# A transformer kernel on one core: first-phase summary in fp16 pairs, layer-norm rows on ScalarE, expert weights on GpSimd, new orders of the tail

### What does this kernel compute?

```python
def _L1_xattn_ref(query, kv, Wq, Wg, bg, Wkv, Wo):
    q = query @ Wq.T
    gate = jax.nn.sigmoid(query @ Wg.T + bg)
    k, v = jnp.split(kv @ Wkv.T, 2, axis=-1)
    ...
    q, k = _feature_map(q), _feature_map(k)      # where(x > 0, x + 1, exp(x))
    kv_summary = jnp.einsum('bhsd,bhse->bhde', k, v)
    k_sum = k.sum(axis=-2)
    z = 1.0 / (jnp.einsum('bhld,bhd->bhl', q, k_sum)[..., None] + EPS)
    attn = jnp.einsum('bhld,bhde->bhle', q, kv_summary) * z
    return attn * gate @ Wo.T
# _L1_ffn_ref, per expert e of the 8 (top 2 of each token, scores normalised):
    h = up * jax.nn.silu(gate)
    out_rows = out_rows + jnp.where(m, h, 0) @ expert_down[e]
    out = out.at[token_slots].add(out_rows * scores_sorted[:, None])
# the four parts
x = x + _L0_xattn_ref(_layernorm(x), ctx_2048, ...)
x = x + _L0_ffn_ref(_layernorm(x), ...)
x = x + _L1_xattn_ref(_layernorm(x), ctx_2048, ...)
x = x + _L1_ffn_ref(_layernorm(x), ...)
```

### What does the change do?

- Opening: the summary is three fp16 products (keys and values split in two parts each) in place of one fp32 product. Steps take two context tiles at a time, four PSUM banks and three buffers of the split operands, and TensorE's loop runs the summary two pairs behind the projection. The exponential and the relu of the feature map are on ScalarE, the sum on VectorE, the fp16 splits of the keys on GpSimd. x is loaded after the first weight stage, and its normalising, turning and splitting sit inside the first steps. The loops are written out.
- Tail: GpSimd makes each row's scale and shift, ScalarE applies them. The gate's bias is added by two fp16 products in place of one fp32 product. GpSimd multiplies the silu rows by the routing weights, and VectorE multiplies the result by the up rows in one product. The four lists have new orders (not shown; `rs` and `sw` are GpSimd's new stages, `nm` moved to ScalarE's list).
- The last group of attention issues the ternary splits of the weights after the rows' output scaling.

The core of the diff:

```diff
+            def norm(n, hf, p):
+                act.wait_ge(tl[f"rs{n}"], nth(f"rs{n}", hf, p))
+                for j in (2 * p, 2 * p + 1):
+                    t = hf * 4 + j
+                    last = act.activation(xn4[hf][:, j, :], x_tile(hf, j), ACT.Identity, scale=rstd[:, t:t + 1],
+                                          bias=shift[:, t:t + 1])
+                last.then_inc(tl[f"nm{n}"], 1)
...
-            def norm(n, hf, p):
+            def row_scales(n, hf, p):
                 at = slice(hf * 4 + 2 * p, hf * 4 + 2 * p + 2)
                 pool.wait_ge(tl[f"st{n}"], nth(f"st{n}", hf, p))
                 step(pool.tensor_tensor(rstd[:, at], mv[:, at, 1], eps_ln[:, at], ALU.add))
                 step(pool.tensor_tensor(rstd[:, at], rstd[:, at], mhalf[:, at], ALU.pow))
-                for j in (2 * p, 2 * p + 1):
-                    t = hf * 4 + j
-                    last = pool.tensor_scalar(xn4[hf][:, j, :], x_tile(hf, j), mv[:, t, 0:1], rstd[:, t:t + 1],
-                                              ALU.subtract, ALU.mult)
-                last.then_inc(tl[f"nm{n}"], 1)
+                step(pool.tensor_tensor(shift[:, at], mv[:, at, 0], rstd[:, at], ALU.mult))
+                pool.tensor_tensor(shift[:, at], shift[:, at], minus[:, at], ALU.mult).then_inc(tl[f"rs{n}"], 1)
...
+            def weigh(hf, j):
+                pool.wait_ge(tl["ch"], nth("ch", hf, 0))
+                pool.wait_ge(tl["si1"], nth("si1", hf, j))
+                s = sil[hf][:, j % 2, :].rearrange("p (e n) -> p e n", e=NE)
+                pool.tensor_tensor(s, s, pb[hf][:, j, :].unsqueeze(2).broadcast_to([P, NE, P]), ALU.mult)\
+                    .then_inc(tl["sw"], 1)
...
             def experts(hf, j):
-                dve.wait_ge(tl["ch"], nth("ch", hf, 0))
-                dve.wait_ge(tl["si1"], nth("si1", hf, j))
+                dve.wait_ge(tl["sw"], nth("sw", hf, j))
                 dve.wait_ge(tl["up1"], nth("up1", hf, j))
                 up = wide(hf, 2)
-                for e in range(NE):
-                    last = dve.scalar_tensor_tensor(hh[hf][:, j, e * P:(e + 1) * P], up[:, e * P:(e + 1) * P],
-                                                    pb[hf][:, j, e:e + 1], sil[hf][:, j % 2, e * P:(e + 1) * P],
-                                                    ALU.mult, ALU.mult)
-                last.then_inc(tl["mu"], 1)
+                dve.tensor_tensor(hh[hf][:, j, :], up, sil[hf][:, j % 2, :], ALU.mult).then_inc(tl["mu"], 1)
...
-                    mm(o, ones[0:1, :], bgs[:, :], start=True, stop=False)
+                    mm(o, ones16[:, :], bg_h[:, :], start=True, stop=False)
+                    mm(o, ones16[:, :], bg_l[:, :], start=False, stop=False)
...
-            sp.dma_start(xs[:, :].rearrange("p (t d) -> p t d", t=TILES),
-                         x.rearrange("(t p) d -> p t d", p=P)).then_inc(in_x, 16)
             for i, (parts, n, scale, hi, lo) in enumerate(loads):
+                if i == 1:
+                    sp.dma_start(xs[:, :].rearrange("p (t d) -> p t d", t=TILES),
+                                 x.rearrange("(t p) d -> p t d", p=P)).then_inc(in_x, 16)
...
-            def l1_summary(b, n, par, nrows, first, final):
-                pe.wait_ge(l1_k, n + 1)
-                for c in range(DC):
-                    last = mm(PS[:, (TB, OB)[b % 2] + c, 0:129], kf_s[0:nrows, par, c * P:(c + 1) * P],
-                              vf_s[0:nrows, par, c, :], start=first, stop=final)
+            def l1_summary(n):
+                b, t, slot = n // L1_STEPS, n % L1_STEPS, n % 3
+                m, rows = l1_shape(n)
+                if t == 0:
+                    wait(pe, l1_R, b - 1)
+                    if b == 1:
+                        pe.wait_ge(ln_lo, 4)
+                pe.wait_ge(l1_vl, n + 1)
+                pe.wait_ge(l1_lo, n + 1)
+                for j in range(m):
+                    for c in range(DC):
+                        o = PS[:, (TB, OB)[b % 2] + c, :]
+                        fh, fl = (f[0:rows, slot, j, c * P:(c + 1) * P] for f in (f_h, f_l))
+                        mm(o[:, 0:129], fh, w_vh[0:rows, slot, j, c, :], start=t + j == 0, stop=False)
+                        mm(o[:, 0:128], fh, w_vl[0:rows, slot, j, c, :], start=False, stop=False)
+                        last = mm(o[:, 0:129], fl, w_vh[0:rows, slot, j, c, :], start=False, stop=t == L1_STEPS - 1)
                 last.then_inc(l1_sum, 1)
 
-            def l1_last(b, t):
-
-                l1_summary(b, b * CT + t, (b + t) % 2, P, False, t == CT - 1)
-
-            pe.wait_ge(ln_lo, 4)
-            for b in range(B):
-                n = b * CT
-                p0, p1 = b % 2, (b + 1) % 2
-
-                pe.wait_ge(set_lo, FIRST if b == 0 else FIRST + 4 * (b - 1) + 2)
-                l1_proj(b, n, p0, CREM, (CT - 1) * P)
-                if b:
-                    l1_last(b - 1, CT - 2)
-                l1_proj(b, n + 1, p1, P, 0)
-                if b:
-                    l1_last(b - 1, CT - 1)
-                l1_proj(b, n + 2, p0, P, P)
-                wait(pe, l1_R, b - 1)
-                l1_summary(b, n, p0, CREM, True, False)
-                with pe.Fori(0, (CT - 3) // 2) as i:
-                    l1_proj(b, n + i * 2 + 3, p1, P, i * (2 * P) + 2 * P)
-                    l1_summary(b, n + i * 2 + 1, p1, P, False, False)
-                    l1_proj(b, n + i * 2 + 4, p0, P, i * (2 * P) + 3 * P)
-                    l1_summary(b, n + i * 2 + 2, p0, P, False, False)
-            l1_last(B - 1, CT - 2)
-            l1_last(B - 1, CT - 1)
+            pe.wait_ge(in_const, 16)
+            for n in range(L1_ALL + 2):
+                if n < L1_ALL:
+                    l1_proj(n)
+                if LN_AT <= n < LN_AT + 4:
+                    turn_x(n - LN_AT)
+                if n >= 2:
+                    l1_summary(n - 2)
...
-            def l1_step(n, par, nrows):
+                copy(xT_h[:, c, half * BANK:(half + 1) * BANK], PS[:, OB + k % 2, :]).then_inc(ln_hi, 1)
+
+            def l1_step(n):
+                m, rows = l1_shape(n)
+                b0 = n % 2 * 2
                 act.wait_ge(l1_mm, n + 1)
-                wait(act, l1_k, n - 1)
-                copy(k_s[0:nrows, par, :], PS[0:nrows, SB + par, 0:256], 1 / WS).then_inc(l1_copy, 1)
-                act.wait_ge(l1_min, n + 1)
-                act.activation(ex_s[0:nrows, par, :], ex_s[0:nrows, par, :], ACT.Exp).then_inc(l1_exp, 1)
+                wait(act, l1_phi, n - 1)
+                k = PS[0:rows, b0:b0 + m, 0:256]
+                act.activation(ex_s[0:rows, n % 2, 0:m, :], k, ACT.Exp, bias=lnws[0:rows, :], scale=1 / WS)
+                act.activation(re_s[0:rows, n % 2, 0:m, :], k, ACT.Relu).then_inc(l1_relu, 1)
+                wait(act, l1_sum, n - 2)
+                copy(w_vh[0:rows, n % 3, 0:m, :, 0:P],
+                     PS[0:rows, b0:b0 + m, 256:512].rearrange("p j (c e) -> p j c e", c=DC), 1 / WS).then_inc(l1_vh, 1)
 
             act.wait_ge(made_const, 1)
-            l1_walk(act, l1_step, set_hi_part)
+            for n in range(L1_ALL):
+                l1_step(n)
+                if LN_AT <= n < LN_AT + 4:
+                    x_hi(n - LN_AT)
+                for i in l1_load(n):
+                    set_hi_part(i)
...
+            def l1_step(n):
+                m, rows = l1_shape(n)
+                b0 = n % 2 * 2
+                dve.wait_ge(l1_relu, n + 1)
+                wait(dve, l1_lo, n - 1)
+                dve.scalar_tensor_tensor(f_s[0:rows, n % 2, 0:m, :], ex_s[0:rows, n % 2, 0:m, :], WS,
+                                         re_s[0:rows, n % 2, 0:m, :], ALU.min, ALU.add).then_inc(l1_phi, 1)
+                dve.wait_ge(l1_vh, n + 1)
+                wait(dve, l1_sum, n - 2)
+                dve.scalar_tensor_tensor(w_vl[0:rows, n % 3, 0:m, :, :],
+                                         PS[0:rows, b0:b0 + m, 256:512].rearrange("p j (c e) -> p j c e", c=DC), 1 / WS,
+                                         w_vh[0:rows, n % 3, 0:m, :, 0:P], ALU.mult, ALU.subtract).then_inc(l1_vl, 1)
...
+            def l1_step(n):
+                m, rows = l1_shape(n)
+                pool.wait_ge(l1_phi, n + 1)
+                wait(pool, l1_sum, n - 2)
+                f, hi, lo = f_s[0:rows, n % 2, 0:m, :], f_h[0:rows, n % 3, 0:m, :], f_l[0:rows, n % 3, 0:m, :]
+                pool.tensor_copy(hi, f).then_inc(l1_hi, 1)
+                pool.wait_ge(l1_hi, n + 1)
+                pool.tensor_tensor(lo, f, hi, ALU.subtract).then_inc(l1_lo, 1)
```

More of the change, by code:

```diff
@@ L115 @@
[L115 to L119, removed]
@@ L139 @@
 SLOTS = 2
+L1_STEPS = (CT + 1) // 2
+L1_ALL = B * L1_STEPS
+L1_LOADS = {0: 0, 2: 1, 3: 2, 5: 3}
+LN_AT = 2
 def width(lt):
@@ L277, in build @@
         bgs = sb("bgs", [1, D], F32)
+        bg_h = sb("bg_h", [1, D], F16)
+        bg_l = sb("bg_l", [1, D], F16)
+        ones16 = sb("ones16", [1, P], F16)
         ident16 = sb("ident16", [P, P], F16)
```

(80 more changed lines are left out.)

173 lines of the change are left out of this document (89 added, 84 removed).

### What does the profiler show before the change?

One profiled execution on the slowest core, in us unless ns is written; L12 is line 12 of the kernel. 1 busy time (PEld: TensorE's weight loads), 2 busy tenths in 40 slices (PEclk: granted clock), 3 DMA queues, 4 the chain that ended last, 5 costly groups with the idle time before them and its releaser, 6 DMA issues.

```text
span 1353.6 us, 30595 instructions
## 1 busy us (share of the span) xinstructions
PE 1215.0 (90%) x11443; PEld 914.0 (68%) x11443; DVE 1021.0 (75%) x2067; ACT 823.1 (61%) x1916; POOL 761.6 (56%) x964
## 2 busy tenths in 40 slices
PE   3888789999999999999999999999999556778898
PEld 2555467877777777877778777777777444455557
DVE  5777678788878887878788788877888485973654
ACT  3555577767767676676767677677676452453331
POOL 2000386857758586675867658586686375822210
PEclk9999899999999999999999999999999787886899
DMA  7531068687977879788786876878778891000000
GB/s 250 169 102 38 1 118 148 125 148 136 178 144 126 141 128 145 133 177 138 136 148 125 140 137 126 147 122 151 137 130 148 177 214 26 1 1 1 0 1 31
DMA packets 499933, 156.99 MB, mean 116 GB/s; under 512 B 484800, under 2 KB 493776, under 8 KB 499792
## 3 DMA queue, kind: packets, MB, share of 16 engines
q1 hardware_dynamic: 497664, 147.77, 58.9%
q0 software_dynamic: 2128, 7.35, 2.1%
HBM read 29.12 MB, written 4.33 MB: 25 GB/s over the span
## 4 chain that ended last, share of the span: by engine, by line
PE 67%; DVE 15%; DMA 6%; POOL 5%; ACT 4%; issue 3%; SPq 0%; POOLq 0%; ACTq 0%; DVEq 0%
PE PS L1164 13%; PE PS L1166 13%; PE PS L1165 13%; PE PS L1320 7%; PE PS L1316 7%; PE PS L1317 7%; DVE mx L1648 4%; DMA pT_h<-ph 3%; DMA pT_l<-pl 2%; DVE pl L1668 2%; POOL xn L891 2%; PE PS L1269 1%; PE PS L665 1%; ACT ctx_h L1393 1%; POOL rstd L888 1%
## 5 line engine op out<-in xcount | busy, mean ns | idle before, releaser
L1648 DVE TENSOR_REDUCE mx<-PS 128x1 f32<-128x512 f32 (+2 forms) x512 | 297.0, 622 | 137.6 <-PE PS L1166 136.4
L1316 PE MATMUL PS<-v_h,pT_h 128*128 128x129 f16 (+1 forms) x1856 | 229.4, 224 | 23.2 <-DMA pT_h<-ph 13.7
L1317 PE MATMUL PS<-v_l,pT_h 128*128 128x128 f16 (+1 forms) x1856 | 229.4, 222 | 0.0
L1864 POOL CAST ph<-pr_end 128x705 f16<-128x705 f32 (+1 forms) x128 | 109.1, 853 | 184.5 <-ACT pr_end L1459 171.7
L1316 PEld LDWEIGHTS PS<-v_h,pT_h 128*128 128x128 f16 (+1 forms) x1856 | 184.5, 99 | 27.5 <-DMA pT_h<-ph 15.2
L1164 PE MATMUL PS<-kT_h,qT_h 128*128 128x512 f16 (+2 forms) x512 | 182.0, 356 | 7.3 <-ACT pr L1459 7.3
L1317 PEld LDWEIGHTS PS<-v_l,pT_h 128*128 128x128 f16 (+1 forms) x1856 | 184.7, 100 | 2.5
L1459 ACT ACTIVATE pr<-PS,nb 128x1024 f32<-128x1024 f32 x128 | 144.0, 1125 | 64.9 <-DVE nb L1656 64.9
L1165 PE MATMUL PS<-kT_l,qT_h 128*128 128x512 f16 (+2 forms) x512 | 181.2, 354 | 0.0
L1166 PE MATMUL PS<-kT_h,qT_l 128*128 128x512 f16 (+2 forms) x512 | 181.1, 354 | 0.0
L1668 DVE TENSOR_TENSOR pl<-pr,ph 128x1024 f16<-128x1024 f32 x128 | 172.5, 1348 | 0.0
(11 more groups left out here) (287 smaller groups left out, 2969.4 us busy)
## 6 DMA issues: line engine op xcount, KB each, us to landing
stage<-in_ctxT SPq DMA_DIRECT2D x8, 800.5 KB, 5.3
lanes<-in_w_lanes SPq DMA_DIRECT2D x16, 192.0 KB, 4.2
stage<-in_wq SPq DMA_DIRECT2D x4, 512.0 KB, 3.7
stage<-in_wo SPq DMA_DIRECT2D x4, 512.0 KB, 3.9
pT_h<-ph SPq DMA_TRANSPOSE x128, 4.3
pT_l<-pl SPq DMA_TRANSPOSE x128, 4.2
ctx_kept<-ctx_h SPq DMA_DIRECT2D x2, 800.5 KB, 6.7
ctx_kept<-ctx_l SPq DMA_DIRECT2D x2, 800.5 KB, 8.3
```

Source lines behind the costliest of these rows:

```text
L1316: mm(PS[:, OB, 0:DH + 1], pT_h[0:rows, slot, t, :], v_h[0:rows, par, v, :], start=t == 0, stop=False)
L1317: mm(PS[:, OB, 0:DH], pT_h[0:rows, slot, t, :], v_l[0:rows, par, v, :], start=False, stop=False)
L1648: dve.reduce_max(mx[:, c:c + 1], PS[:, c, 0:cols(u % LT, c)], AX_X).then_inc(mx_part, 1)
L1864: pool.tensor_copy(ph[:, slot, HALF:LAST + w], pr_end[:, 0:BANK + w]).then_inc(pool_hi, 1)
```

### How fast was the old version?

| | us |
|---|---|
| median of 3 runs | 1352.47 (1347.48 to 1353.33) |
| the profiled execution, its own time | 1355.68 |
| its span | 1353.6 |
| PE busy | 1215.0 (90%) |
| DVE busy | 1021.0 (75%) |
| ACT busy | 823.1 (61%) |
| POOL busy | 761.6 (56%) |

### What happened to the run time?

Change in run time: -2.9%.

| | before | after |
|---|---|---|
| median of 4 runs, us | 1352.9 | 1313.14 |
| range, us | 1347.48 to 1353.85 | 1307.77 to 1315.8 |
| span of the profiled execution, us | 1353.6 | 1313.9 |

The ratio is 0.9709 with a 95% interval of 0.9668 to 0.975: 40 us less, and inside the interval 34 to 45 us.

The account below looks back on a forecast made before the run. The prediction took the chains of the opening and the tail to set the time, with attention untouched and passing their savings on whole: 1352.5 - 21 - 6 - 4 - 1 = 1320.5 us, given as 1321, range 1305 to 1338 us.

Parts of the forecast that it names:

- End near 115.5 us: 21 us less: Opening: fp16 summary, better hidden splits and an earlier first projection end it near 115.5 us, 21 us less.
- the 6 forecast: Opening: with the load of x off the path, the first projection starts about 6 us sooner.
- I leave 6 us: Opening: pairs with three buffers hide most of the splits, leaving 6 us of TensorE stalls.
- about 21 us: Opening before the change: 112 us less 90.5 us of TensorE's own pace, taken as stalls, mostly at splits.
- slower rival: Opening: GpSimd, new there, sets the pace; 28 pairs take 143 us, the whole 1366 us; chance of slower 0.06.
- Works at the pace of its row operation, 5.1 us a pair: Opening: GpSimd at 1.28 us for 256 elements needs 5.1 us a pair against TensorE's 3.4.
- 6 us less, nearly all of it on the chain: Tail: fp32 bias products cost 9.7 us, sixteen more fp16 ones take back 3, so 6 us less.
- 1 us for each of four layer norms, 4 us: Tail: normalising on ScalarE overlaps with GpSimd's row scales, saving 1 us per layer norm, 4 us.
- 1 us less: Tail: experts' product falls from eight 0.34 us pieces to one of about 1.3 us, on the chain only at the end.

### Why was the prediction right, and where it missed?

The forecast was 1321 us (1305 to 1338), 32 us less, of which 21 from the opening and 11 from the tail. Measured were 1313.14 us, 40 less. The direction and the range held. The closeness of the number is in part luck: the traces show the opening 16 us shorter and not 21, the tail 21.0 us shorter and not 11, and the two misses have opposite signs. For what mattered most in the tail the sum had no term.

Below, "the tail" is the stretch of the trace from the first product with the Hadamard matrix to the last one of the experts' down weights. It took 215.7 us before, and 194.7, 195.7 and 196.0 us (mean 195.5) in three kernels that share the new one. A ratio is the time over that of the kernel before, run beside it; the changed kernel has 0.9709.

**Main cause of the outcome.** Two things carry most of the 40 us: the new opening, and the new orders of the stages in the tail. With the opening of before put back alone, the kernel took 1332.0 us, ratio 0.9819: the opening is worth 15 us. With the old stage lists of TensorE, VectorE and ScalarE put back alone, all moved work kept, it took 1330.8 us, again 0.9819: 15 us, of which a few may come from where ScalarE's new rows were put in the old list. The reverse agrees: with the new lists kept and the fp32 bias, the rows on GpSimd and the experts' product on VectorE put back, the tail took 202.1 us, so the new orders alone are worth 13.6 us of it. These three parts together are worth 6.6 us in the trace (3.5 us by the ratio of 0.9735, which can't be told from 0.9709).

**"End near 115.5 us: 21 us less" (opening).** The mechanism was right, the size too large. The start came 8.8 us sooner (15.64 us against 24.4), more than the 6 forecast. But the last summary ended at 120.1 us, 16 us sooner than before; the openings of six executions with this code were 17.7 us sooner on average by the first row maximum, and putting the old one back cost 15 us. The term that was mis-sized is "I leave 6 us" for stalls. After the start, 97 us were forecast and 104.4 measured: TensorE idles 10.8 us in place of 6, and its first 12 products start 0.43 us apart where the later ones start 0.22, 2.5 us more. The old opening starts in the same slow way: of the "about 21 us" that the forecast called stalls there, only 16.1 are idle time. The trace shows a wait that the forecast had only in its slower rival: 8.4 us, in five waits, for the low part of the keys from GpSimd. Of these, 5.0 us fall where GpSimd makes its sine and cosine tables between the steps: with the tables made first, no such wait is left there, 2.8 us remain behind the last pairs, and the kernel took 1310.2 us (0.9658 of before).

**"Works at the pace of its row operation, 5.1 us a pair" (the slower rival).** It did not happen. GpSimd's subtraction over 512 elements takes 1.15 us where nothing disturbs it and the cast 0.6, 1.8 us a pair against the 3.4 of TensorE. The row operation with per-row scalars, 1282 ns for 256 elements, was the wrong row to scale from.

**"6 us less, nearly all of it on the chain" (the gate's bias in fp16).** The price was read at a low clock. Before, its 16 fp32 products cost 9.7 us in a stretch with a granted clock of 0.64. With them put back alone under the new orders, the same 16 cost 5.6 us, at a granted clock of 1.00, and the two fp16 products a tile cost 4.3 us. What the type is worth there is 2.4 us: the stretch from the first to the last bias product, 108 products, takes 16.3 us with the fp16 bias and 18.7 with the fp32 one. That the products were on the chain holds, as the tail grew by 2.2 us, which is about all of it; that kernel took 1317.3 us, ratio 0.9717. The new orders by themselves had already taken the fp32 products from 9.7 to 5.6 us. Under the old orders the fp16 products took 5.4 us, at a granted clock of 0.76, so there the forecast was nearer.

**"1 us for each of four layer norms, 4 us" (rows on ScalarE).** About right: 3.0 us in the tail's trace, 1.6 us by the ratio, with the rows back on GpSimd alone (1319.6 us). TensorE's waits for these rows shrank by more, from 10.6 to 3.2 us.

**"1 us less" (experts' product).** Not shown. With all of it back on VectorE the kernel took 1313.4 us, and the whole time shows no difference. Its tail took 1.8 us more, but TensorE waited 0.2 us for the product, and the stretch of the experts was longer since it began at a lower granted clock, before the first of VectorE's pieces. VectorE's part fell from 2.15 to 1.22 us a tile (8 pieces of 0.34 us overlap, so their sum of 2.75 overstates them). In the experts' stretch of the changed kernel TensorE is busy for 73.10 of 73.10 us.

**The missing term: the new orders.** The forecast gave them nothing. The length of the tail, in us:

| the tail | bias, rows and experts' product as before | as after |
|---|---|---|
| old orders | 215.7 | 210.6 |
| new orders | 202.1 | 195.5 |

The orders gain in two ways. With the parts as before they take away only 2.6 us of TensorE's idle time (39.3 to 36.6, counted to the end of the kernel) but 11.1 us of its busy time (180.8 to 169.7) for the same 1177 products, at a granted clock of 0.92 in place of 0.88. With the new parts they take away 10.2 us of idle time (40.1 to 30.0) and 5.7 of busy time (174.7 to 168.9) for the same 1176 products, at 0.92 in place of 0.89. An estimate from these figures, with the two levels of 1.2 and 2.4 GHz: 0.88 over 220.0 us is 53 us at the lower level, 0.92 over 206.3 us is 33; the 20 us between them can be worth up to 10, most of the 11.1.

Where it happens can be seen at the gate's products. Before, TensorE was busy for 2.73 of the 8 us from 1204 to 1212 us, with 3.5 us of waits for layer-norm rows, and the gate's products that followed ran at a granted clock of 0.50 at first and 0.64 on the mean. Under the new orders with the parts as before it was busy for 7.83 of the 11.4 us ahead of them (1192.8 to 1204.2 us), and they ran at 1.00. Section "What's actually happening" of the page "TensorE: Matmul & The Clock Gate" of the Trainium skill says that the clock is set by how busy TensorE has been of late. The two stretches agree with that. The share of idle time in the whole tail does not tell the clock: it is 17.8% before at 0.88, and 17.8% at 0.92 under the new orders with the old parts.

The waits for layer-norm rows need both changes: 14.8 us before; 15.1 with the rows on ScalarE under the old orders; 10.6 with the rows on GpSimd under the new orders; 3.2 with both. For the second of these the trace names one reason: TensorE waited 5.9 of the 15.1 us for rows whose scale and shift had been ready for 4.4 to 5.4 us, since ScalarE's list had other stages first. That is the place that was chosen for them in the old list, and not a property of the old order.

**What stays open.** Which entries of the lists carry the 14 to 15 us was not tried; no run moved a single entry. The new place of the weights' splits in the last group of attention was in every kernel but the one before; from the last row maximum to the tail it shows no gain (30.9 us before, 29.0 to 32.9 in the others). The 3.5 us by which attention was shorter lie within its scatter, 5.2 us over eight kernels with one attention code. The whole times leave wide bounds: if the intervals of the two ratios are taken as independent, the opening is worth 7 to 22 us and the orders 8 to 22, and each stretch of a trace rests on one execution.

### What carries over to other kernels?

Where several engines walk fixed lists, a change of the lists is a term of its own. Its worth is not bounded by idle time: here the orders alone took away 2.6 us of idle and 11.1 us of busy time, as the products behind the waits then ran at the higher clock. So read the duration of a product together with the granted clock of its stretch before it is put into a sum: the fp32 bias products fell from 9.7 to 5.6 us by the orders alone. A single part, put back alone, tells what that part is worth beside the rest; the parts here gave 7 of 20 us, and only the lists put back alone gave the other share. If old lists are tried with moved work, check in the trace that the moved stages do not wait for their turn in the list. Compare stretches between dated events when the effects are smaller than the spread of the whole time, take the spread of a stretch from kernels that share it, and look in the trace for the wait that a difference of a few us is put down to.

### What did the runs show of the hardware?

VectorE and GpSimd kept each other waiting in the opening. Timeline of after around 93 us, GpSimd and then VectorE (start us, us):

```profile
93.61 2.55 POOL L1878 TENSOR_TENSOR f_l<-f_s,f_h 128x512 f16<-128x512 f32 x1
...
102.58 1.15 POOL L1878 TENSOR_TENSOR f_l<-f_s,f_h 128x512 f16<-128x512 f32 x1
```

```profile
93.38 1.76 DVE L1585 SCALAR_TENSOR_TENSOR wsf_l<-stage,wsf_h 128x1536 f16<-128x1536 f32 x1
95.07 1.37 DVE L1620 SCALAR_TENSOR_TENSOR f_s<-ex_s,re_s 65x256 f32<-65x256 f32 x1
```

GpSimd's subtraction takes 1.15 us undisturbed and 2.55 when VectorE has begun a two-input operation from SBUF 0.23 us before it: VectorE's ends at 95.14, and GpSimd's ends 1.02 us later, at 96.16. Then VectorE's next one, over 256 elements, which takes 0.41 us alone, takes 1.37 and ends at 96.44, 0.28 us after GpSimd's. The rows look as if the two ran one after the other and not side by side. Section "Who interferes with whom" of the page "SBUF — State Buffer" of the Trainium skill says that a VectorE instruction with two SBUF inputs contends with a GpSimd instruction that reads SBUF, and that the ports which the two share are an exclusive lock. These rows agree. VectorE's operation with one PSUM operand (`w_vl`, 128x512) took 0.68 us beside GpSimd's cast at 92.8 us, as it does elsewhere in the opening.

One product's price depends on the clock of its stretch: the fp32 product of one row by 256 columns takes 710 ns on the mean at a granted clock of 0.64 and 426 ns at 1.00; the fp16 one takes 268 to 278 ns at 1.00.
